# Causal mask on VectorE instead of TensorE, logit matmuls in column halves, and a new order, in a layer of attention and coupling network

**Profile.** How to read it: one execution, slowest core, us unless ns; L and a number is a source line. 1 busy time by engine, 2 the same in 40 slices (tenths; PEclk the granted TensorE clock), 3 DMA queues, 4 the chain that set the end, 5 groups by cost and what they waited for, 6 DMA issues and landing times. The chain is left out here.

```text
span 821.7 us, 13556 instructions
## 1 busy us (share of the span) xinstructions
PE 769.9 (94%) x4320; PEld 601.5 (73%) x4320; DVE 564.9 (69%) x1352; ACT 498.3 (61%) x1148; POOL 384.7 (47%) x476
## 2 busy tenths in 40 slices
PE   4689999999999999999999987999999999999982
PEld 3478888888888888888888874666656666665741
DVE  3577788778777887877887863357665656766554
ACT  2366556656565566665566634457786766767663
POOL 3757526725645464375267001245554444555321
PEclk9799999999999999999999998899999989999876
DMA  7000110111011011101100008100010000000011
GB/s 208 0 2 1 52 53 1 52 52 34 19 52 53 3 51 53 39 14 52 52 2 1 1 1 263 45 1 27 27 51 27 26 26 27 26 27 26 27 51 51
DMA packets 34740, 32.38 MB, mean 39 GB/s; under 512 B 3696, under 2 KB 34416, under 8 KB 34672
## 3 DMA queue, kind: packets, MB, share of 16 engines
q1 hardware_dynamic: 34672, 31.53, 12.0%
HBM read 16.85 MB, written 14.68 MB: 38 GB/s over the span
## 5 line engine op out<-in xcount | busy, mean ns | idle before, releaser
L381 POOL TENSOR_TENSOR rope_a<-x_all,cos_sb 128x384 f32<-128x384 f32 x60 | 61.3, 1022 | 187.9 <-ACT x_all L505 185.5
L552 ACT ACTIVATE x_all<-scores_ps,neg_max 128x384 f32<-128x384 f32 (+7 forms) x128 | 94.9, 744 | 52.4 <-DVE neg_max L671 52.0
L578 DVE TENSOR_TENSOR pT_lo<-bank,pT_hi 128x512 fp32r<-128x512 f32 x192 | 103.0, 552 | 23.5 <-ACT pT_hi L505 21.7
L505 ACT ACTIVATE pT_hi<-bank 128x512 fp32r<-128x512 f32 x192 | 89.8, 491 | 42.4 <-PE bank L823 40.4
L1318 PE MATMUL cycle_ps<-h,w_sb 128*128 128x512 f32 x192 | 93.5, 625 | 6.4 <-ACT h L1096 6.4
L671 DVE TENSOR_REDUCE neg_max<-scores_ps 128x1 f32<-128x384 f32 (+7 forms) x128 | 94.6, 750 | 6.7 <-PE scores_ps L796 6.5
L823 PE MATMUL bank<-ident,x_all 128*128 128x128 f32 x576 | 85.9, 274 | 1.7 <-DVE pT_lo L578 0.7
L823 PEld LDWEIGHTS bank<-ident,x_all 128*128 128x128 f32 x576 | 67.1, 140 | 11.3 <-DVE v_lo L578 1.2
L1145 DVE TENSOR_TENSOR x0T_lo<-made_ps,x0T_hi 128x512 fp32r<-128x512 f32 x32 | 20.6, 686 | 78.5 <-ACT x0T_hi L1061 78.5
L715 PE MATMUL scores_ps<-k_hi,q_hi 128*128 128x512 f32 (+1 forms) x192 | 73.6, 383 | 0.1
L715 PE MATMUL oT_ps<-pT_hi,v_hi 128*128 128x512 f32 x192 | 72.7, 379 | 0.0
(11 more groups left out here) (130 smaller groups left out, 2028.9 us busy)
## 6 DMA issues: line engine op xcount, KB each, us to landing
x_all<-x SPq DMA_DIRECT2D x16, 512.0 KB, 3.9
out<-x_all SPq DMA_DIRECT2D x16, 512.0 KB, 2.9
x<-x_all SPq DMA_DIRECT2D x12, 512.0 KB, 2.9
x_all<-x SPq DMA_DIRECT2D x6, 1024.0 KB, 6.8
x_all<-wqkv SPq DMA_DIRECT2D x1, 512.0 KB, 5.1
sin_sb<-sin_t SPq DMA_DIRECT2D x1, 512.0 KB, 7.0
cos_sb<-cos_t SPq DMA_DIRECT2D x1, 256.0 KB, 5.7
x<-wo SPq DMA_DIRECT2D x1, 256.0 KB, 5.4
```

The costliest lines, as they stand in the source:

```text
L381: engine.tensor_tensor(rope_a[:].rearrange("p (c d) -> p c d", d=HALF), qk[t].rearrange("p (c d) -> p c d", d=HALF), cos, ALU.mult).then_i ...
L505: return nc.scalar.activation(out, in_, ACT.Copy)
L552: nc.scalar.activation(probs[u % 2][:, k, 0:keys], scores_ps[k % 2][:, 0:keys], ACT.Exp, bias=neg_max[:, u * G + k:u * G + k + 1], accum_o ...
L578: return dve.tensor_tensor(out, whole, hi.bitcast(F32), ALU.subtract)
```

**Old kernel.**

| quantity | value |
|---|---|
| median time of three executions | 821.33 us |
| the profiled execution, time and span | 823.53 us and 821.7 us |
| TensorE matmuls busy | 769.9 us (94%) |
| TensorE weight loads busy | 601.5 us (73%) |
| VectorE busy | 564.9 us (69%) |
| ScalarE busy | 498.3 us (61%) |
| GpSimd busy | 384.7 us (47%) |
| mean granted clock of TensorE, share of full speed | 0.956 |
| weight load of a logit matmul (L1337), median | 192 ns |

**Reference program.**

```python
# x = x + attention(layernorm(x));  x = x + coupling(layernorm(x))
k = apply_rope(x @ Wk.T)                          # one key/value head of 128, two query heads
v = x @ Wv.T
q = apply_rope(einsum('btd,hkd->bhtk', x, Wq))
scores = einsum('bhtk,bsk->bhts', q, k) * HS ** -0.5
w = softmax(where(causal, scores, -inf), axis=-1)
x = x + einsum('bhts,bsk->bhtk', w, v).transpose(...).reshape(B, T, 256) @ Wo.T

# coupling, on y = layernorm(x)
gf = global_net(y.mean(axis=1))                   # 256 -> 128 -> 64 -> 1, gelu, sigmoid
out = y
for _ in range(3):
    tf = sigmoid(gelu(gelu(gelu(out @ w1 + b1) @ w2 + b2) @ w3 + b3) @ w4 + b4)
    coupling = 0.1 + adaptive_range * (0.7 * gf + 0.3 * tf - 0.5) * 2.0
    out = out + coupling * twist(out)             # twist permutes and negates blocks of features
x = x + out
```

**Change tried.** The mask becomes a float32 tile of 128 x 1024 in SBUF, and VectorE adds it to the scores while it takes the row maximum; it writes the negated masked scores to SBUF, where ScalarE takes the exponential in place. TensorE waits for VectorE's result instead of ScalarE's before it writes a score buffer again. Scores over more than 512 keys are taken in two equal column parts. Each logit matmul becomes two of 64 tokens, written to partitions 0 to 63 and 64 to 127. The order lists of both phases are replaced for all engines; of these only the TensorE list of the second phase is shown.

```diff
-            pool.memset(ident_b[:], 0.0).then_inc(zeroed, 1)
-            pool.memset(mask_b[:], 0.0).then_inc(zeroed, 1)
+            pool.memset(mask[:], 0.0).then_inc(zeroed, 1)
...
+            pool.affine_select(out=mask[:, T - P:], in_=mask[:, T - P:], compare_op=ALU.is_ge,
+                               fill=MASKED, base=0, pattern=[[-1, P]],
                                channel_multiplier=1).then_inc(consts_ready, 1)
...
                         act.wait_ge(max_ready, s + 1)
-                        if k == 0:
-                            before = (u - 2) % len(UNITS)
-                            at_least(act, p_turned, (bb - (u < 2)) * BATCH_STEPS
-                                     + FIRST_STEP[before] + STEPS[before])
-                        nc.scalar.activation(probs[u % 2][:, k, 0:keys], scores_ps[k % 2][:, 0:keys],
-                                             ACT.Exp, bias=neg_max[:, u * G + k:u * G + k + 1],
+                        tile = probs[u % 2][:, k, 0:keys]
+                        nc.scalar.activation(tile, tile, ACT.Exp, scale=-1.0,
+                                             bias=neg_max[:, u * G + k:u * G + k + 1],
                                              accum_out=row_sum[n][:, u * G + k:u * G + k + 1]
                                              ).then_inc(probs_ready, 1)
...
                         dve.wait_ge(scores_done, bb * BATCH_SCORES + u * G + k + 1)
-                        dve.tensor_reduce(neg_max[:, u * G + k:u * G + k + 1],
-                                          scores_ps[k % 2][:, 0:keys], AX_X, ALU.max,
-                                          negate=True).then_inc(max_ready, 1)
+                        if bb == u == k == 0:
+                            dve.wait_ge(consts_ready, 2)
+                        if k == 0:
+                            before = (u - 2) % len(UNITS)
+                            at_least(dve, p_turned, (bb - (u < 2)) * BATCH_STEPS
+                                     + FIRST_STEP[before] + STEPS[before])
+                        parts = -(-keys // (G * P))
+                        ps = scores_ps[k % 2][:].rearrange("p (a c) -> p a c", c=G * P)
+                        masked = probs[u % 2][:, k, 0:keys].rearrange("p (a c) -> p a c", a=parts)
+                        dve.tensor_tensor_reduce(out=masked, in0=ps[:, 0:parts, 0:keys // parts],
+                                                 in1=mask[:, T - keys:].rearrange(
+                                                     "p (a c) -> p a c", a=parts),
+                                                 scale=-1.0, scalar=-MASKED,
+                                                 op0=ALU.add, op1=ALU.min,
+                                                 accum_out=neg_max[:, u * G + k:u * G + k + 1]
+                                                 ).then_inc(max_ready, 1)
...
-                        at_least(pe, probs_ready, s - 1)
+                        at_least(pe, max_ready, s - 1)
                         tile = slice(k * P, (k + 1) * P)
                         ps = scores_ps[k % 2]
-                        for at in range(0, keys, G * P):
-                            cols = slice(at, min(at + G * P, keys))
-                            mm = split_product(ps[:, cols], (q_hi[g][h][:, tile], q_lo[g][h][:, tile]),
-                                               (k_hi[n][:, cols], k_lo[n][:, cols]),
-                                               last=cols.stop < keys)
-
-                        mm = nc.tensor.matmul(ps[:, keys - P:keys], ident_b[:], mask_b[:],
-                                              start=False, stop=True)
+                        parts = -(-keys // (G * P))
+                        width = keys // parts
+                        for part in range(parts):
+                            at = part * G * P
+                            cols = slice(part * width, (part + 1) * width)
+                            mm = split_product(ps[:, at:at + width],
+                                               (q_hi[g][h][:, tile], q_lo[g][h][:, tile]),
+                                               (k_hi[n][:, cols], k_lo[n][:, cols]))
                         mm.then_inc(scores_done, 1)
...
 PERIODS = {
     "tensor": [
-        ("h2", -2, 1), ("h3", -1, 0), ("h2", -3, 2), ("h3", -2, 1), ("turn", 0, 0), ("turn", 0, 1),
-        ("h3", -3, 2), ("dot", -1, 0), ("global", 0, 0), ("dot", -2, 1), ("global", 0, 1),
-        ("dot", -3, 2), ("global", 0, 2), ("product", 0, 0), ("spread", -1, 1), ("spread", -2, 2),
-        ("product", 0, 1), ("product", 0, 2), ("product", 0, 3), ("h2", 0, 0),
+        ("h3", -3, 1), ("turn", -1, 0), ("turn", -1, 1), ("dot", -2, 0), ("h3", -4, 2),
+        ("dot", -3, 1), ("global", -1, 0), ("dot", -4, 2), ("global", -1, 1), ("global", -1, 2),
+        ("product", -1, 0), ("spread", -2, 1), ("spread", -3, 2), ("product", -1, 1),
+        ("product", -1, 2), ("product", -1, 3), ("h2", -1, 0), ("h2", -2, 1), ("h3", -1, 0),
+        ("h2", -3, 2),
...
                         for t in range(tiles):
-                            mm = nc.tensor.matmul(logits[:, t, :], h3[c][:, t * P:(t + 1) * P],
-                                                  f.w4_sb[:], start=True, stop=True)
+                            for half in range(2):
+                                tokens = slice(half * HALF, (half + 1) * HALF)
+                                mm = nc.tensor.matmul(logits[tokens, t, :],
+                                                      h3[c][:, t * P + half * HALF:
+                                                            t * P + (half + 1) * HALF],
+                                                      f.w4_sb[:], start=True, stop=True)
                         mm.then_inc(dot_done[c], 1)
```

More of the change, by code:

```diff
@@ L56 @@
     "tensor": [
[L57 to L79, removed]
+        ("attend", -1, 2, 5), ("attend", -1, 2, 6), ("attend", -1, 2, 7), ("turn_qk", 0, 0, 1),
@@ new lines @@
+        ("turn_qk", 0, 0, 2), ("project", 0, 1, 1), ("turn_p", -1, 3, 1), ("scores", 0, 0, 0),
+        ("scores", 0, 0, 1), ("turn_p", -1, 3, 2), ("turn_p", -1, 3, 3), ("attend", -1, 3, 0),
+        ("turn_p", -1, 3, 4), ("attend", -1, 3, 1), ("turn_p", -1, 3, 5), ("attend", -1, 3, 2),
+        ("project", 0, 1, 2), ("project", 0, 1, 3), ("scores", 0, 0, 2), ("scores", 0, 0, 3),
+        ("attend", -1, 3, 3), ("scores", 0, 1, 0), ("turn_p", -1, 3, 6), ("attend", -1, 3, 4),
+        ("turn_p", -1, 3, 7), ("turn_p", 0, 0, 0), ("scores", 0, 1, 1), ("attend", -1, 3, 5),
@@ new lines @@
+        ("turn_p", 0, 0, 1), ("turn_p", 0, 0, 2), ("attend", -1, 3, 6), ("attend", -1, 3, 7),
+        ("scores", 0, 1, 2), ("scores", 0, 1, 3), ("turn_p", 0, 0, 3), ("turn_qk", 0, 1, 0),
+        ("turn_qk", 0, 1, 1), ("attend", 0, 0, 0), ("turn_qk", 0, 1, 2), ("attend", 0, 0, 1),
+        ("output", -1, 1, 0), ("attend", 0, 0, 2), ("attend", 0, 0, 3), ("turn_x", 1, 0, 0),
+        ("output", -1, 1, 1), ("turn_x", 1, 0, 1), ("scores", 0, 2, 0), ("output", -1, 1, 2),
+        ("scores", 0, 2, 1), ("output", -1, 1, 3), ("project", 1, 0, 0), ("scores", 0, 2, 2),
@@ new lines @@
+        ("turn_p", 0, 1, 0), ("project", 1, 0, 1), ("turn_p", 0, 1, 1), ("scores", 0, 2, 3),
+        ("project", 1, 0, 2), ("turn_p", 0, 1, 2), ("scores", 0, 3, 0), ("turn_p", 0, 1, 3),
+        ("attend", 0, 1, 0), ("attend", 0, 1, 1), ("attend", 0, 1, 2), ("attend", 0, 1, 3),
+        ("scores", 0, 3, 1), ("turn_p", 0, 2, 0), ("turn_p", 0, 2, 1), ("project", 1, 0, 3),
+        ("scores", 0, 3, 2), ("turn_p", 0, 2, 2), ("attend", 0, 2, 0), ("turn_p", 0, 2, 3),
+        ("turn_p", 0, 2, 4), ("scores", 0, 3, 3), ("turn_x", 1, 1, 0), ("attend", 0, 2, 1),
@@ L80 @@
+        ("output", 0, 0, 0), ("turn_x", 1, 1, 1), ("output", 0, 0, 1), ("attend", 0, 2, 2),
+        ("turn_p", 0, 2, 5), ("attend", 0, 2, 3), ("turn_p", 0, 2, 6), ("attend", 0, 2, 4),
+        ("turn_p", 0, 2, 7), ("turn_p", 0, 3, 0), ("output", 0, 0, 2), ("project", 1, 1, 0),
+        ("output", 0, 0, 3), ("turn_qk", 1, 0, 0),
     ],
     "scalar": [
-        ("turn_p", -1, 3, 2), ("turn_p", -1, 3, 3), ("turn_p", -1, 3, 4), ("scores", 0, 0, 0),
-        ("scores", 0, 0, 1), ("turn_p", -1, 3, 5), ("turn_p", -1, 3, 6), ("project", 0, 1, 2),
@@ L84 @@
[L84 to L95, removed]
@@ L96 @@
-        ("turn_qk", 1, 0, 0), ("turn_qk", 1, 0, 1), ("project", 1, 1, 0), ("turn_qk", 1, 0, 2),
-        ("close", 0, 2), ("project", 1, 1, 1), ("turn_p", 0, 3, 1),
+        ("scores", -1, 1, 0), ("close", -2, 3), ("turn_p", -1, 0, 3), ("turn_qk", -1, 1, 0),
+        ("turn_qk", -1, 1, 1), ("turn_qk", -1, 1, 2), ("scores", -1, 1, 1), ("turn_x", 0, 0, 0),
+        ("turn_x", 0, 0, 1), ("scores", -1, 1, 2), ("scores", -1, 1, 3), ("close", -1, 0),
+        ("project", 0, 0, 0), ("turn_p", -1, 1, 0), ("scores", -1, 2, 0), ("scores", -1, 2, 1),
@@ new lines @@
+        ("prepare", 0), ("project", 0, 0, 1), ("turn_p", -1, 1, 1), ("scores", -1, 2, 2),
```

(74 more changed lines are left out.)

**Forecast.** TensorE was taken to bound the kernel where the change acts. Mask matmuls (5 to 15 us) and column parts (2 us) gave a likely saving of 11 us, the second half zero: 821 - 11 gives 810 us, range 797 to 824.

**Outcome.** The edit saved 2.8% of the run time.

The kernel after takes 796.91 us (median of four executions, 795.86 to 801.99), the kernel before 821.62 us beside it: the ratio of their means is 0.9719, with a 95% interval of 0.9658 to 0.9779. The change saves about 25 us.

The account below looks back on a forecast made before the run.

Parts of the forecast that it names:

- the mask matmuls: Attention: removing 128 mask matmuls saves 0.04 to 0.12 us each on TensorE, 5 to 15 us in all.
- The equal column parts: Attention, 640-key rows only: two equal parts replace 512 and the rest, about 0.1 us for each of 16, 2 us.
- Work moved between VectorE and ScalarE: Attention: these engines are busy 69% and 61% of the span, so work moved between them should stay off the path.
- zero for the second phase: Second half: half-width logit matmuls and the new order were both counted as zero saving.
- an overlap of the two column halves: Second-half logit matmuls: the two column halves may overlap; counted as zero.
- the stretches at the lower clock: Second half: the new order can move them; clock 0.94 over 280 us stands for about 17 us, counted as zero.
- The size of a logit matmul: Second half: 0.125 us each, set by weight loading; twenty-four half-column loads, 134 ns each, should cost nearly the same as twelve.
- The forecast way to a slower kernel: Second half: each half-width logit matmul costs the old 0.125 us, 192 more add 24 us, 834 us; slower by over 1% 0.15.

**Why the prediction was right on the first phase and missed the second.**

The forecast was faster, 810 us with a range of 797 to 824. Measured were 796.91 us: faster, just below the lower end of the range, with more than twice the forecast gain. The forecast counted 11 us, all of them in the first phase (the attention). In the profiled executions the first phase gave 15.1 us and the second (the coupling network) 11.5.

**The main cause, first phase: the mask matmuls.** The prediction said that TensorE bounds the attention and that each of the 128 mask matmuls costs 0.04 us and up to 0.08 more on the product behind it, 5 to 15 us, and took about 9 of it. The mechanism was right, the size lay near the top: with 128 such matmuls put back into the changed kernel, adding zeros, the second phase began 13.7 us later (494.1 instead of 480.4 us). At the full clock four batches took 227.24 instead of 220.97 us with them, 0.098 us for each matmul, 12.5 us for 128; the other 1.2 us go with a longer stretch at the lower clock (1.2 GHz instead of 2.4) in the first batch of that execution. The 12.5 us are most of the 15.1 us that the first phase gave.

The rest is small. The changed operations with the old orders of all engines kept 14.2 of the 15.1 us, so the new order of the attention is worth about 1 us. The equal column parts were forecast at 2 us and not measured alone; by the starts of TensorE a row tile of 640 keys took 0.95 to 0.97 us after and 1.03 to 1.06 before, the latter without its mask matmul, about 1.4 us for the 16 of them.

**Work moved between VectorE and ScalarE** was forecast to stay off the path, and did. VectorE's masked minimum takes 752 ns in the median, the reduction took 750; a read of its accumulator of 83 ns comes with each, unforeseen, 10.6 us in all. ScalarE's exponential takes 772 ns from SBUF, 755 from PSUM. None of this shows in the start of the second phase: the mask matmuls, the column parts and the order make about 15 us without it.

**The step that failed: zero for the second phase.** The prediction said that twice as many logit matmuls with half the columns cost nearly the same time (it named an overlap of the two column halves as possible), that the new order can move the stretches at the lower clock, and counted zero for both. The second phase became 11.5 us shorter. Its parts:

- The size of a logit matmul was wrong. It was set from the duration of a 64-column weight load (134 ns, against 192 for 128 columns). Its starts show the real price: 0.033 us for a half, 0.066 for 128 tokens, against 0.113 to 0.12 for a whole one. With both halves written to the same partitions, so that the two column halves cannot take turns, a half took 0.054 us. The Trainium skill, TensorEngine Tiling (Array Packing), section Key Properties, says that tiles of the array can load weights and multiply in parallel; these 0.033 and 0.054 us agree.
- At a full clock little of that gain was left at the end. A round (two groups of 512 tokens) took 34.85 us before and 34.74 after. The new order alone makes it longer: with whole logit matmuls in the new order it took 35.71 us, and the quick ones take 0.97 us from that. In the old order they take 0.43 (34.42 us). In the new order TensorE waits for ScalarE (6.4 us in all for the third activation ahead of its logits, 2.8 us in the global network; 0.6 and 0.3 us before).
- In the two profiled executions most of the gain is the clock. TensorE falls to 1.2 GHz in, or just behind, the stretch in which it has only logit and global matmuls of one or two columns. In such dips it stood 37.6 us before and 20.5 us after, between first and last product. A dip of 3.41 us costs a round 1.63 us, one of 6.83 us costs 3.12; so the difference is worth 7.8 of the 9.9 us that were gained between the products. The rest of the 11.5 us lies in the first rounds and at the end, and was not taken apart.
- How large the clock's share is over all executions stays open. The dips differ from one execution to the next: the granted clock was 0.957 to 0.970 in the four executions of the kernel after, and 0.956 in the profiled one of before but 0.958 to 0.968 in fourteen others. The one of before with 0.968, as much as in the profiled one of after, took 817.66 us against 796.88. Less the 15.1 us of the first phase that leaves 5.7 us for the second phase at the same mean clock, more than the 3.7 us (11.5 - 7.8) that the account of the dips leaves in the profiled pair. No trace shows where the dips of that execution lay.
- Neither half of the change does this alone. With the quick logits in the old order the second phase lasted 324.7 us (44.4 us at the lower clock), with whole logits in the new order 329.0 us (34.1 us), against 326.2 before and 314.7 after. The new order alone lengthens a round, and the old order with quick logits is the quickest at a full clock (34.42 us a round) but has a dip in five of the six rounds between the first and the last.
- That the clock is cause and not company was tried by filling that stretch of the old order, with quick logits, by five wide matmuls a round: the lower clock went from 44.4 to 30.7 us, and the time stayed (807.45 us against 808.77) although the filling costs 7.8 us over the rounds. This shows the direction; it did not bring the clock back as a whole. How the order and the logits together keep it up is not shown: stretches of the same matmuls have a dip in some rounds and none in others.

The Trainium skill, TensorE: Matmul & The Clock Gate, section HAM oscillation, tells of a clock that falls in each turn of a loop because the engine waits there for data. No wait of that kind is in the trace of the kernel before: TensorE is recorded as busy for 37.91 of 37.97 us in a round with a dip.

**The forecast way to a slower kernel**, that a half costs as much as a whole logit matmul, 24 us more, did not come about: eight halves took 0.26 us where four whole ones took 0.47.

**What to carry to other kernels.**

On an engine that is busy all the time, price an instruction by the starts around it: the mask matmul held TensorE for 0.04 us but cost about 0.10, most of it on its successor, and a half logit matmul cost 0.033 us though its weight load lasts 138 ns in the records. Where the granted clock is below 1, compare rounds of the same kernel with and without a dip before counting anything else, and look at the clock of several executions; an order that is slower at the full clock can win by keeping the clock (34.74 against 34.42 us a round, but 796.91 against 808.77 us in all). And test the parts of such a change together and apart: here one half gained 1.5 us in the second phase and the other lost 2.8, and together they gained 11.5.

**What the runs showed of the hardware.**

- The clock fell although TensorE was recorded as busy (37.91 of 37.97 us in a round of the kernel before), in or just behind a run of matmuls of one or two columns; wide matmuls put among them cut the lower clock from 44.4 to 30.7 us.
- Matmuls of 64 stationary columns that take turns between the two column halves start every 0.033 us on average, in one half every 0.054 us, whole ones of 128 columns every 0.113 to 0.12 us.
- A bfloat16 matmul of 128 columns between float32 products cost 0.098 us on average at the full clock, of which its own place took 0.03 to 0.07.
- The minimum along the row together with an elementwise addition brought a second instruction on VectorE, the read of the accumulator, 83 ns each.
